# Even and odd nodes in separate tiles, and sixteen output groups of which ten are added within the last round

**Profile.** The page is one execution under the profiler, slowest core; times in us unless marked ns, Lnnn a source line. Parts: engine busy times, 40 slices in busy tenths (PEclk is TensorE's granted clock), DMA queues, the critical chain, the costliest instruction groups (busy, mean ns, idle before and its releaser), DMA issues.

```text
span 442.6 us, 7775 instructions
## 1 busy us (share of the span) xinstructions
PE 420.8 (95%) x2488; PEld 368.7 (83%) x2488; DVE 376.4 (85%) x994; ACT 300.6 (68%) x571; POOL 111.6 (25%) x209
## 2 busy tenths in 40 slices
PE   7679999979999999999999999999999999999995
PEld 6457888869899989898788888999999988887874
DVE  5899999997788889898778878878878788888895
ACT  3779999954576666667767766766767755575552
POOL 3678441413779676640000000000000000000000
PEclk9999999999999999999999999999999999999998
DMA  8920000000000000000000000000000000012116
GB/s 242 331 77 1 1 3 0 0 0 1 2 0 1 1 0 0 0 0 2 1 0 1 0 1 0 0 3 1 0 1 0 2 0 1 0 32 65 48 47 191
DMA packets 14213, 11.74 MB, mean 27 GB/s; under 512 B 995, under 2 KB 12390, under 8 KB 13926
## 3 DMA queue, kind: packets, MB, share of 16 engines
q1 hardware_dynamic: 12118, 10.18, 7.6%
q10 hardware_dynamic: 2064, 1.18, 1.0%
HBM read 7.16 MB, written 4.19 MB: 26 GB/s over the span
## 4 chain that ended last, share of the span: by engine, by line
PE 62%; DVE 24%; issue 6%; ACT 4%; DVEq 1%; DMA 1%; ACTq 0%
PE ps L1070 37%; PE ps L1203 12%; PE ps L1207 6%; DVE score L777 5%; DVE score L743 4%; DVE xs L791 3%; DVE stats L692 2%; PE ps L1132 2%; DVE stats L733 2%; ACT work L604 1%; DVE work L813 1%; PE ps L1050 1%; DVE h_lo L840 1%; ACT work L652 1%; PE ps L1150 1%
## 5 line engine op out<-in xcount | busy, mean ns | idle before, releaser
L652 ACT ACTIVATE work<-ps,bl 128x512 f32<-128x512 f32 (+2 forms) x204 | 111.2, 628 | 28.5 <-PE ps L1207 21.3
L1070 PE MATMUL ps<-h_hi,wl_hi 128*128 128x512 f32 (+3 forms) x252 | 94.6, 375 | 2.2 <-DVE h_lo L840 1.3
L1070 PE MATMUL ps<-h_lo,wl_hi 128*128 128x512 f32 (+3 forms) x252 | 93.7, 372 | 0.0
L1070 PE MATMUL ps<-h_hi,wl_lo 128*128 128x512 f32 (+3 forms) x252 | 93.4, 371 | 0.0
L642 ACT ACTIVATE work<-work 128x512 f32<-128x512 f32 (+2 forms) x56 | 31.6, 572 | 45.3 <-DVE work L937 34.5
L1070 PEld LDWEIGHTS ps<-h_hi,wl_hi 128*128 128x128 f32 x252 | 47.5, 189 | 10.8 <-issue 2.3
L1070 PEld LDWEIGHTS ps<-h_lo,wl_hi 128*128 128x128 f32 x252 | 47.5, 188 | 7.2
L505 POOL TENSOR_SCALAR v_norm<-xs,scale,shift 128x128 f32<-128x128 f32 x64 | 42.9, 684 | 41.6 <-DVE s_lo L862 35.1
L1070 PEld LDWEIGHTS ps<-h_hi,wl_lo 128*128 128x128 f32 x252 | 47.5, 189 | 6.4
L1203 PE MATMUL ps<-s_hi,wl_hi 128*128 128x512 f32 (+2 forms) x144 | 51.9, 362 | 0.0
L1203 PE MATMUL ps<-s_hi,wl_lo 128*128 128x512 f32 (+2 forms) x144 | 51.2, 358 | 0.0
(11 more groups left out here) (139 smaller groups left out, 923.5 us busy)
## 6 DMA issues: line engine op xcount, KB each, us to landing
result<-xs SPq DMA_DIRECT2D x12, 256.0 KB, 2.3
work<-in_w_ih_t SPq DMA_DIRECT2D x1, 1024.0 KB, 9.7
work<-in_w_hh_t SPq DMA_DIRECT2D x1, 1024.0 KB, 8.6
xs<-in_x SPq DMA_DIRECT2D x2, 256.0 KB, 3.8
xs<-in_x SPq DMA_DIRECT2D x1, 512.0 KB, 6.6
result<-xs SPq DMA_DIRECT2D x4, 128.0 KB, 2.5
result<-xs ACTq DMA_DIRECT2D x4, 128.0 KB, 2.8
adj_raw<-in_adj ACTq DMA_DIRECT2D x1, 256.0 KB, 6.6
```

Of the source, the lines that this page charges most:

```text
L652: nc.scalar.activation(lw[:, par, g, 0:cols], ps[:, 4 * par + g, 0:cols], ACT.Tanh if g == G else ACT.Sigmoid, bias=bl[:, (p - 1) * GATES ...
L1070: ins = nc.tensor.matmul(dst, a, b, start=start and n_ == 0, stop=stop and n_ == 2)
```

**Timings so far.**

- time, median of 3: 444.08 us (443.96 to 446.4)
- the profiled execution's own time: 444.39 us
- its span: 442.6 us
- granted TensorE clock, mean: 0.997
- PE busy: 420.8 us (95%)
- DVE busy: 376.4 us (85%)
- ACT busy: 300.6 us (68%)
- POOL busy: 111.6 us (25%)
- chain that ended last: PE 62%, DVE 24%, issue 6%, ACT 4%

**Computes.**

```python
h = jnp.maximum(_layernorm(x, axis=-1), 0.0)
x = x + gat(h, adj, W, a)            # masked softmax attention
h = jnp.maximum(_layernorm(x, axis=-1), 0.0)
x = x + gcn_lstm(h, adj, ...)

def gcn_lstm(x, adj, ...):
    h = relu(einsum('ts,bsh->bth', adj, x @ Wg0 + bg0))
    h = relu(einsum('ts,bsh->bth', adj, h @ Wg1 + bg1))
    for p in range(1, 5):
        nw = Tv // p
        wins = h[:, :nw * p, :].reshape(Bv * nw, p, Hd)
        last = lstm_last(Wih[p - 1], Whh[p - 1], ..., wins)     # p steps from a zero state
        idx = jnp.arange(nw) * p + (p - 1)
        h = h.at[:, idx, :].set(last.reshape(Bv, nw, Hd))
    return h
```

**Modification.** Node 2p+u of a graph now lies in partition p of tile u, so tile 0 holds the even nodes and tile 1 the odd ones. The loads of x, adj and adj_t take two neighbouring rows of DRAM for a partition, the copies of the adjacency matrix permute its columns, and `result` is written in the order "all even nodes, all odd nodes". An output group is (r8, u, h): four tiles of one parity u, of four graphs. A group with u = 0 needs the joins of steps 0 and 2 only, one with u = 1 needs the last step. Ten groups are transposed in slots 0 to 6 of the last round, two each in slots 2, 3 and 6 and none in slot 7; six are left behind it, one of them through the residual path. The join of step 2 of parity 0 is moved from slot (3, 0) to the end of slot (2, 0). TensorE waits for both joins of step 2 (`joined`) ahead of its work behind the round. Memory on chip: the 32-byte pads behind some tiles go, two small tiles move to the small ones, and one gap fills the small tiles up to a multiple of 512 bytes.

```diff
-    x_v = x.rearrange("b (u p) f -> p (b u) f", p=P)
-    out_v = out.rearrange("b (u p) f -> p (b u) f", p=P)
+    x_v = x.rearrange("b (p u) f -> p b (u f)", u=2)
+    out_v = out.rearrange("b (p u) f -> p b u f", u=2)
...
-        LINE = 16
+        UNIT, ROW = 8, 128
+        small_units = [0]
 
         def sb(name, shape, dt=fp32):
-
-            tensor = ctx.enter_context(nc.sbuf_tensor(name, shape, dt))
-            words = math.prod(shape[1:])
-            if 0 < words % LINE <= LINE // 2:
-                ctx.enter_context(nc.sbuf_tensor(f"{name}_pad", [P, LINE // 2], fp32))
-            return tensor
+            small_units[0] += -(-math.prod(shape[1:]) // UNIT)
+            return ctx.enter_context(nc.sbuf_tensor(name, shape, dt))
+
+        def fill_row():
+
+            gap = -small_units[0] * UNIT % ROW
+            if gap:
+                ctx.enter_context(nc.sbuf_tensor("row_gap", [P, gap], fp32))
...
-        WITHIN = PAIRS // 2
-
-        SUMMED = [8, 9, 15]
-        HALVED = [12, 13, 15, 14]
...
+        SLOTS = [[(0, 0, 0)], [(0, 0, 1)], [(0, 1, 0), (0, 1, 1)], [(1, 0, 0), (1, 0, 1)], [(1, 1, 0)], [(1, 1, 1)],
+                 [(2, 0, 0), (2, 0, 1)], []]
+        SUMMED = [(2, 1, 0)]
+        HALVED = [(3, 1, 0), (3, 1, 1)]
+        TAIL = [(3, 0, 0), (2, 1, 1), (3, 0, 1), (3, 1, 0), (3, 1, 1)]
+        ADDED = [g for slot in SLOTS for g in slot] + TAIL
+        TAIL_BANK = {(3, 0, 0): 0, (2, 1, 0): 1, (2, 1, 1): 2, (3, 0, 1): 3, (3, 1, 0): 4, (3, 1, 1): 5}
...
+        def tiles_of(g):
+            r8, u, h = g
+            b = 8 * r8 + 4 * h
+            return xs[:, :, :].rearrange("p (b u) f -> p b u f", u=2)[:, b:b + 4, u, :]
...
             for (lo, cnt), arrived in zip(X_GROUPS, x_in):
-                sp.dma_start(xs[:, lo:lo + cnt, :], x_v[:, lo:lo + cnt, :]).then_inc(arrived, 16)
+                sp.dma_start(xs[:, lo:lo + cnt, :].rearrange("p (b u) f -> p b (u f)", u=2),
+                             x_v[:, lo // 2:(lo + cnt) // 2, :]).then_inc(arrived, 16)
...
-            nc.vector.tensor_scalar(adj_neg[:, :, :], adj_raw[:, :, :], 0.0, MASKED, ALU.is_equal, ALU.mult
+            nc.vector.tensor_scalar(even_odd(adj_neg), of_pairs(adj_raw), 0.0, MASKED, ALU.is_equal, ALU.mult
                                     ).then_inc(adj_neg_ok, 1)
...
-                    ins = ins_of(to[:, :, :, 4 * q + k:N:12],
+                    first = P * (k % 2) + 2 * q + k // 2
+                    ins = ins_of(to[:, :, :, first:first + 6 * (RUNS[q] - 1) + 1:6],
                                  lambda v: v[:, :, run].rearrange("f c (a b) -> f c b a", b=2))
...
-                        if p == LAST and k > 0:
+                        if p == LAST and k > 0 and (r, k, par) != (END, LAST - 1, 0):
                             join(r, k - 1, par)
-                        if r == END and (k, par) == (0, 1):
-                            add_pair(1)
-                        elif r == END and (k, par) != (LAST - 1, 1):
-                            add_pair(2 * k + par + 1)
+                        q8 = 2 * k + par
+                        if r == END and q8 == 1:
+                            add(SLOTS[1][0])
+                        elif r == END and q8 < 6:
+                            add(SLOTS[q8 + 1][0])
                         if (k, par) == (LAST - 1, 0):
                             result_h(r, par)
                         elif (k, par) != (p - 1, 1):
                             part_hi(r, k, par)
                             full_h(r, k, par)
                             part_lo(r, k, par)
-                        if r == END and (k, par) == (0, 1):
-                            add_pair(2)
-
+                        if r == END and q8 == 1:
+                            add(SLOTS[2][0])
+                            add(SLOTS[2][1])
+                        elif r == END and q8 < 6:
+                            for g in SLOTS[q8 + 1][1:]:
+                                add(g)
+                        if (r, k, par) == (END, LAST - 2, 0):
+                            dve.wait_ge(c_lo[0], part_base[END] + LAST - 1)
+                            join(END, LAST - 2, 0)
+
+            add(TAIL[0])
             result_h(END, 1)
-            for q in range(WITHIN, PAIRS):
-                if q not in SUMMED:
-                    add_pair(q)
+            for g in TAIL[1:]:
+                add(g)
...
-                            if r == END and g == I and 2 * k + par > 2:
-                                pe.wait_ge(d_out, 2 * k + par)
+                            if r == END and g in (I, G) and 2 * k + par > 2:
+                                slot = SLOTS[2 * k + par - 1]
+                                if (I, G).index(g) < len(slot):
+                                    pe.wait_ge(*added(slot[(I, G).index(g)]))
...
-            pe.wait_ge(c_act[0], a_total - 1)
-            residual(8)
             pe.wait_ge(c_h[0], h_total)
-            sum_pair(8)
-            residual(9)
-            sum_pair(9)
-            transpose_pair(10)
-            pe.wait_ge(d_out, WITHIN)
-            transpose_pair(11)
-            pe.wait_ge(c_act[1], a_total - 1)
-            residual(15)
+            pe.wait_ge(joined, 2)
+            transpose_group(TAIL[0])
+            residual(SUMMED[0])
+            sum_group(SUMMED[0])
+            transpose_group(TAIL[1])
+            transpose_group(TAIL[2])
             pe.wait_ge(c_h[1], h_total)
-            transpose_pair(12)
-            sum_pair(15)
-            transpose_pair(13)
-            transpose_pair(14)
+            transpose_group(TAIL[3])
+            transpose_group(TAIL[4])
```

More of the change, by code:

```diff
@@ L95, in preln_gat_gcn_lstm_kernel @@
         adjT_lo = sb("adjT_lo", [P, 2, N], fp32r)
-        wext = sb("wext", [P, D + 2])
         wa2 = sb("wa2", [P, P])
         wt = sb("wt", [P, D])
-        a12 = sb("a12", [P, 2])
         wg_raw = sb("wg_raw", [P, 2, D])
@@ L113, in preln_gat_gcn_lstm_kernel @@
         ident_r = sb("ident_r", [P, P], fp32r)
+        wext = sb("wext", [P, D + 2])
+        a12 = sb("a12", [P, 2])
         bl_raw = sb("bl_raw", [P, 2, SKIPS * GATES])
@@ L129, in preln_gat_gcn_lstm_kernel @@
         warm = sb("warm", [P, 1])
+        fill_row()
         with ExitStack() as early:
@@ L235, in preln_gat_gcn_lstm_kernel @@
         e_out = sem("e_out")
+        joined = sem("joined")
         stored = sem("stored")
@@ L278, in preln_gat_gcn_lstm_kernel, with added, bank_out @@
         END = len(ROUNDS) - 1
-        WITHIN = PAIRS // 2
-        SUMMED = [8, 9, 15]
-        HALVED = [12, 13, 15, 14]
[L288 to L299, removed]
+        SLOTS = [[(0, 0, 0)], [(0, 0, 1)], [(0, 1, 0), (0, 1, 1)], [(1, 0, 0), (1, 0, 1)], [(1, 1, 0)], [(1, 1, 1)],
[5 more added lines that the diff above has]
+        TAIL_BANK = {(3, 0, 0): 0, (2, 1, 0): 1, (2, 1, 1): 2, (3, 0, 1): 3, (3, 1, 0): 4, (3, 1, 1): 5}
+        def added(g):
+            if g in SUMMED:
+                return e_out, SUMMED.index(g) + 1
+            return d_out, ADDED.index(g) + 1
+        def bank_out(g):
+            for q, slot in enumerate(SLOTS):
+                if g in slot:
+                    k, par = divmod(q, 2)
+                    return 4 * par + F if k == 0 else 4 * (1 - par) + (I, G)[slot.index(g)]
+            return TAIL_BANK[g]
+        def tiles_of(g):
+            r8, u, h = g
+            b = 8 * r8 + 4 * h
+            return xs[:, :, :].rearrange("p (b u) f -> p b u f", u=2)[:, b:b + 4, u, :]
         def steps_of(r):
@@ L355, in preln_gat_gcn_lstm_kernel, with out_of, of_pairs, even_odd @@
         result_of = [result[:, i, :] for result in (result0, result1) for i in range(2)]
+        def out_of(g):
+            r8, u, h = g
+            b = 8 * r8 + 4 * h
+            return out_v[:, b:b + 4, u, :]
+        def of_pairs(a):
+            return a[:, :, :].rearrange("p u (r s) -> p u s r", s=2)
+        def even_odd(a):
+            return a[:, :, :].rearrange("p u (s r) -> p u s r", s=2)
         def wl(part, p, m):
@@ L376, in _, with store @@
             sp.dma_start(b1_row[:, :], b_gcn1.rearrange("(o f) -> o f", o=1).to_broadcast([P, D])).then_inc(gcn_w_in, 16)
[L379 to L387, removed]
+            def store(g, lo, hi):
+                sp.wait_ge(*added(g))
+                sp.dma_start(out_of(g)[:, lo:hi, :], tiles_of(g)[:, lo:hi, :]).then_inc(stored, 16)
+            for g in [g for slot in SLOTS for g in slot] + [(3, 0, 0), (2, 1, 0), (2, 1, 1), (3, 0, 1)]:
+                store(g, 0, 4)
+            for g in HALVED:
+                store(g, 0, 2)
             sp.wait_ge(stored, 16 * (PAIRS + len(HALVED)))
@@ L439, in _ @@
                     pool.wait_ge(adjT_in, 16)
-                    done(nc.gpsimd.tensor_copy(adjT_hi[:, :, :], adjT_raw[:, :, :]))
-                    nc.gpsimd.tensor_tensor(adjT_lo[:, :, :], adjT_raw[:, :, :], adjT_hi[:, :, :].bitcast(fp32),
+                    done(nc.gpsimd.tensor_copy(even_odd(adjT_hi), of_pairs(adjT_raw)))
```

(76 more changed lines are left out.)

**Estimate beforehand.** TensorE, gapless in the last round, was taken to set the end; with the change it waits for VectorE's second join. Last sum 1.2 us later, perhaps 0.3 us back at the start, placement neutral: 444.9 us, range 443.2 to 446.6.

**After the run.** Change in run time: +0.26%.

The changed kernel takes 445.41 us (median of 22 executions, 444.63 to 448.81), the kernel before, run beside it, 444.0 us (443.6 to 446.4). The ratio is 1.0026, 95% interval 1.0014 to 1.0039: 0.6 to 1.7 us slower, 1.15 us in the middle.

A forecast was written before the change was run, and what follows sets the result against it.

The forecast's parts named there:

- An idle wait of nearly 3 us eats what the fewer groups save: Behind the last gate: TensorE waits nearly 3 us for the second join, eating the saving of five transposes instead of eight groups.
- From the join's end to the last sum some 5.4 us: Behind the second join: first group, residual path, then four groups whose sums queue on VectorE, some 5.4 us in all.
- the last sum ends 1.2 us later: End of VectorE's work: the last sum was to end near 439.7 us instead of 438.48, 1.2 us later.
- 0.44, 1.75 and four sums of 0.65: Behind the second join: 0.44 us for the first group, 1.75 for the residual path, about 0.65 per queued VectorE sum.
- The last round gets 1.4 us longer, 0.88 by transposes and 0.5 by a wait at gate G: Last round: two more groups on TensorE add 0.88 us, waiting once for VectorE's second sum about 0.5; 1.4 us longer.
- Placement in memory is neutral: Whole kernel: the new placement of tiles in on-chip memory was taken to cost and gain nothing.
- x in rows of 1 KB gives back 0.3 us: Start of the kernel: x loaded in rows of 1 KB instead of 512 B may give back 0.3 us.

**Why the prediction was right in its total, and where its steps missed.**

The prediction was 444.9 us with a range of 443.2 to 446.6, and 445.41 was measured; slightly slower was forecast and measured. Two large terms were missing from the sum, about 2 us each, and they had opposite signs: that the total came out so near was luck.

**The main cause of the slower time is the wait that the new order puts behind the last gate, and the low clock that follows it.** TensorE may start its output work only when VectorE has made the second chunk's join, which stood behind the last cell. It idles for 2.98 us. With that join done one slot earlier the kernel took 441.15 us instead of 445.41, and the stretch from the last gate's last matmul to the last sum 6.33 us instead of 10.35. Of these 4.0 us, 1.7 is the clock: with the wait left and TensorE kept busy in it by transposes that nothing reads, the stretch took 8.68 us and the kernel 443.56. The wait stands ahead of all six groups that are left, though by the kernel's text two of them, the one through the residual path among them, read the first chunk's values only; doing these two first was not tried.

- *An idle wait of nearly 3 us eats what the fewer groups save.* Right in mechanism and size: forecast nearly 3 us, measured 2.98. With the gap filled, the stretch was 8.68 us against 8.72 before: the wait used up the whole saving of the smaller amount of work, which is 2.4 us (8.72 less 6.33).
- *From the join's end to the last sum some 5.4 us.* Missed, and with it the forecast that the last sum ends 1.2 us later (it ended 1.9 later): 7.1 us were measured (433.25 to 440.36). The step took durations of matmuls from a stretch where TensorE had never idled. Behind the gap the granted clock was 0.50 until about 437.7, and the residual with its sum took 2.98 us instead of 1.75. With TensorE kept busy the same stretch took 5.4 us (432.39 to 437.80), as forecast, though the terms that the forecast writes down (0.44, 1.75 and four sums of 0.65) come to 4.8 only. The Trainium skill, in "TensorE: Matmul & The Clock Gate", section "Why this matters for your kernels", asks to avoid idle gaps between bursts of matmuls since the clock drops back to its lower level. The traces agree with that: 0.50 was granted behind the gap, and 1.00 where it was filled.
- *The last round gets 1.4 us longer, 0.88 by transposes and 0.5 by a wait at gate G.* The size is right, its parts are not, and they made up for each other. From slot 2 to the last gate's last matmul the round grew by 1.32 us, and by 1.46 (38.20 against 36.74) beside the old order with the same placement of the tiles. (The eight slots are numbered 0 to 7, slot 2k+par being step k of parity par; gate G is the second of a slot's four gates on TensorE.) The transposes cost about 0.44 of that instead of 0.88: one of the two extra groups fell into a wait that was there before, and slot 2 grew by 0.09 us only, slots 3 and 6 by 0.46 and 0.38. The wait cost about 1.0 instead of 0.5: TensorE stood idle for 0.77 us ahead of gate G of slot 7, and that slot grew by 0.50 although it lost its own group. The forecast laid the wait to the join that was moved into slot 4, ahead of a second sum on VectorE. With that join in slot 1 instead, slot 7 lost its wait and kept its second sum, so that reason holds; but the wait came back in slot 4, behind another second sum, and the round was only 0.09 us shorter. What fits both traces is that VectorE has time for the join or for a second sum ahead of the next gate G, and not for both; taking a group out was not tried.
- *Placement in memory is neutral.* Wrong, and the largest miss: putting h_hi and its neighbours on a multiple of 512 bytes, alone and in the old kernel, took it from 444.27 to 442.3 us (ratio 0.9952, interval 0.9931 to 0.9972). The matmuls of 512 columns that read h_hi and h_lo came every 227 ns instead of every 233, and the LSTM rounds up to slot 2 of the last one took 165.62 us instead of 167.03, as in the changed kernel (165.61). Which of the moved tiles makes it stays open. "TensorE: Matmul & The Clock Gate" of the Trainium skill, section "Wait — 56ns, not 53.3ns?", has 215.7 ns for 512 columns back to back at the full clock. Neither pitch here reaches that.
- *x in rows of 1 KB gives back 0.3 us.* Missed: nothing came back. The third group of tiles was taken up 0.75 us earlier, but the first as before (4.24 against 4.25 us), and before the change the chain that ended last did not begin with x at all: it led from the load of the attention vector (landed at 5.03 us) over TensorE's work up to the first scores at 12.20, for which VectorE had waited 1.06 us. Two profiled executions, of the old order with the placement alone and of the changed kernel with TensorE kept busy in its late wait, had a granted clock of 1.00 up to 20 us; they began the second half of the first scores at 13.67 and 13.65 us and the second step of the first LSTM round at 225.32 and 225.29. In the first of them VectorE even waited for the third group until 9.22 us.
- *The stores behind the last sum* took 0.4 us less (3.7 against 4.1), which the sum did not hold. They took 4.1 again in the changed kernel with TensorE kept busy, so the change as such does not shorten them.

So the step that failed worst is the placement, taken as nothing and worth about -2.0 us; the next is the work behind the wait, short by +1.7 us of low clock. They nearly cancelled, and neither stood in the sum. Everything in the change but the placement costs 1.0026 / 0.9952 = 1.0074, some 3.3 us. Beside the old order with the same placement the traces show 1.46 us of it in the last round and 1.6 in the work behind it (10.35 against 8.7).

**What to carry to other kernels.**

When work is taken off the engine that sets the end, look at what that engine now has to wait for first: here a join of 1.08 us, which could be done a slot earlier without making the round longer, turned a saving of 2.4 us in the work behind the last gate into a loss of 1.6. Cost matmuls that stand behind an idle gap of TensorE like this one (3 us) at the lower clock, unless the gap is filled or removed. A change that also moves tiles in memory mixes two effects: run the placement alone in the old kernel before crediting the rest.

**What the runs showed of the hardware.**

- The offset of the tiles from a multiple of 512 bytes moved the pitch of matmuls with 512 fp32r columns from 233 to 227 ns. With fewer columns (336 where looked up) it did not help: twelve took 1.96 us before, and 1.95 to 1.99 with the new placement, in the changed kernel and in the old order alike.
- Idle gaps of 2.98 us on TensorE, in two profiled executions, were followed 0.9 and 0.2 us after their end by 3.3 to 3.4 us at a granted clock of 0.50; 24 transposes of an identity in the gap kept it at 1.00.
- The same code can meet the low clock in one execution and not in another. In the profiled execution of the changed kernel the mean granted clock was 0.83 between 10 and 40 us, with 0.50 from 12 to 14, and the second step of the first LSTM round began at 226.20 us; with TensorE busy in its late wait, a kernel with the same start, it was 1.00 between 10 and 30 us and that step began at 225.29. Where it falls seems to matter: the old order with the new placement had 0.66 between 20 and 30 us, when TensorE did not bound the time, and was there at 225.32. Part of the spread from 444.63 to 448.81 us may lie in this; that was not shown.
